# A third pair of PSUM banks for the convs of blocks 16 to 24, and the inverse-transform rounds spread to blocks 11 to 22

### What is the reference?

```python
h = group_norm(x)
xf = rfft2(h)[:, :32, :32]                 # 32 x 32 modes kept
of = complex_mlp(xf)                       # gelu(xf w1 + b1) w2 + b2, block-diagonal
h = irfft2(of, s=(192, 192)) + h + x
residual = h
feats = gelu(conv1x1(group_norm(h), fe_w, fe_b))
shared = sum(gelu(conv1x1(feats, shared_w[s], shared_b[s])) / 2 for s in range(2))
scores = gate_mlp(feats.mean(axis=(2, 3)))  # 16 experts
vals, idx = top_k(scores, 4)
wts = softmax(vals / 2.0)
out = shared + sum(wts[k] * gelu(conv1x1(feats, expert_w[idx[k]], expert_b[idx[k]])) for k in range(4))
return out + residual
```

### Which lines change?

Convs of blocks 16 to 24 take the pairs 0, 2 and 4 in turn instead of 0 and 2; the last batch does so from block 16 to its end. Each half waits for the gelu that last read its pair. Behind block 16 the first use of banks 4 and 5 waits for the images and for the gate's choice, and the first `srows` of the next image waits for the last gelu that reads them. The rounds move from behind blocks 11 to 18 to behind 11, 13, 15, 16, 18, 19, 21 and 22.

```diff
--- before.py
+++ after.py
@@ -67,7 +67,7 @@
 
 PARTS = ((0, 0, 0, KR), (1, 0, 1, MODES), (1, MODES, 0, MODES))
 LOADS_0, LOADS = 4 * len(PARTS) * 16, 8 * len(PARTS) * 16
-ROUND_AT = (11, 12, 13, 14, 15, 16, 17, 18)
+ROUND_AT = (11, 13, 15, 16, 18, 19, 21, 22)
 
 
 STEP_GROUPS = ((0, 1), (2, 3), (4, 5), (6, 7), (8,))
@@ -128,6 +128,29 @@
 
     b, i = divmod(m, BLOCKS)
     return b, i, *ORDER[i]
+
+
+FREE_FROM, FREE_TO = 16, 25
+
+
+def conv_banks():
+
+
+    banks, free, last = [], [], {}
+    for h in range(2 * B * BLOCKS):
+        b, i = divmod(h // 2, BLOCKS)
+        if FREE_FROM <= i < FREE_TO or (b == B - 1 and i >= FREE_FROM):
+            bank = (0, 2, 4)[(h - 2 * (b * BLOCKS + FREE_FROM)) % 3]
+        else:
+            bank = 2 * (h % 2)
+        banks.append(bank)
+        free.append(last.get(bank, -1) + 1)
+        last[bank] = h
+    return banks, free
+
+
+BANK_OF, GELUS_BEFORE = conv_banks()
+LAST_THIRD = [max(h for h in range(2 * (b + 1) * BLOCKS) if BANK_OF[h] == 4) for b in range(B)]
 
 
 def constants():
@@ -490,6 +513,8 @@
 
                 if v == 0:
                     pe.wait_ge(s_gall, (b + 1) * ROUNDS)
+                    if b:
+                        pe.wait_ge(s_gelu, OPEN + LAST_THIRD[b - 1] + 1)
                 pe.wait_ge(s_h, OPEN + b * PAIRS + v - behind)
                 for y, x, width, at in pieces(v):
                     for p, to in enumerate(halves):
@@ -621,10 +646,15 @@
                     w = w_sel[:, k, 0:C]
                     if n == 0:
                         pe.wait_ge(s_wsel[k], (b + 1) * 16)
-                pe.wait_ge(s_gelu, OPEN + 2 * m + c - 1)
+                h = 2 * m + c
+                if GELUS_BEFORE[h]:
+                    pe.wait_ge(s_gelu, OPEN + GELUS_BEFORE[h])
+                if i == FREE_FROM + 1 and c == 0:
+                    pe.wait_ge(s_h, OPEN + (b + 1) * PAIRS)
+                    pe.wait_ge(s_idx, b + 1)
                 for p, to in enumerate(halves):
                     for q, rows in enumerate(halves):
-                        i = mm(ps[to, 2 * c + q, :], w[rows, :], big_f[rows, v * PAIR + p * BANK:v * PAIR + (p + 1) * BANK], start=True, stop=True)
+                        i = mm(ps[to, BANK_OF[h] + q, :], w[rows, :], big_f[rows, v * PAIR + p * BANK:v * PAIR + (p + 1) * BANK], start=True, stop=True)
                 i.then_inc(s_conv, 1)
 
             pe.wait_ge(s_stw, OPEN + 2 * B)
@@ -746,7 +776,7 @@
                 bias = col(SB0 + k) if i < SBLOCKS else w_sel[:, k, C:C + 1]
                 act.wait_ge(s_conv, 2 * m + c + 1)
                 act.wait_ge(s_add, OPEN + m - YBUFS + 1)
-                a(y_buf[m % YBUFS][:, :, c, :], ps[:, 2 * c:2 * c + 2, :], ACT.Gelu, bias=bias).then_inc(s_gelu, 1)
+                a(y_buf[m % YBUFS][:, :, c, :], ps[:, BANK_OF[2 * m + c]:BANK_OF[2 * m + c] + 2, :], ACT.Gelu, bias=bias).then_inc(s_gelu, 1)
 
             for v in range(CHAINED, EARLY):
                 features(0, v, bank=2 + (v - CHAINED) % 2 * 4)
```

### What does the profiler show before the change?

The page is one execution under the profiler, slowest core; times in us unless marked ns, Lnnn a source line. Parts: engine busy times, 40 slices in busy tenths (PEclk is TensorE's granted clock), DMA queues, the critical chain, the costliest instruction groups (busy, mean ns, idle before and its releaser), DMA issues.

```text
span 1626.3 us, 43474 instructions
## 1 busy us (share of the span) xinstructions
PE 1487.1 (91%) x18000; PEld 632.0 (39%) x18000; DVE 1456.5 (90%) x1533; ACT 1294.9 (80%) x1487; POOL 81.9 (5%) x91
## 2 busy tenths in 40 slices
PE   4789999998999999999999999999999999999886
PEld 2344555555533333334334423433343334333211
DVE  3578777776899999999999899989999999999998
ACT  2344554444798999999999989998999999999997
POOL 2000000000010001000000100010001001000100
PEclk9899999999999999999999999999999999999999
DMA  9999999974825671874477257627752782575034
GB/s 202 225 239 238 227 236 238 237 184 124 167 41 148 173 148 32 208 187 75 102 183 189 29 137 202 148 39 184 179 107 65 183 221 34 132 188 151 5 104 129
DMA packets 202956, 245.55 MB, mean 151 GB/s; under 512 B 129800, under 2 KB 131152, under 8 KB 202800
## 3 DMA queue, kind: packets, MB, share of 16 engines
q1 hardware_dynamic: 200064, 236.15, 63.3%
q0 software_dynamic: 2736, 7.15, 1.4%
HBM read 161.46 MB, written 81.79 MB: 150 GB/s over the span
## 4 chain that ended last, share of the span: by engine, by line
PE 51%; ACT 22%; issue 20%; DVE 3%; DMA 2%; SPq 1%; POOL 1%; POOLq 0%; DVEq 0%; ACTq 0%; PEldq 0%
PE ps L627 32%; ACT y_buf L749 19%; PE ps L497 8%; PE ps L509 7%; DMA big_h<-x 1%; SPq L357 1%; PE ps L485 1%; ACT g_all L690 1%; DVE big_h L1010 1%; PE ps L457 1%; ACT big_f L695 1%; DVE g_all L851 0%; PE ps L467 0%; PE ps L536 0%; PE ps L563 0%
## 5 line engine op out<-in xcount | busy, mean ns | idle before, releaser
L749 ACT ACTIVATE y_buf<-ps,w_sel 128x1024 f32<-128x1024 f32 x576 | 621.1, 1113 | 67.5 <-PE ps L627 67.5
L1010 DVE SCALAR_TENSOR_TENSOR big_h<-y_buf,gate,big_h 128x2048 f32<-128x2048 f32 x287 | 664.8, 2348 | 4.5 <-ACT y_buf L749 2.4
L627 PE MATMUL ps<-big_f,w_sel 64*64 64x512 f32 x4608 | 597.6, 606 | 50.7 <-ACT y_buf L749 50.7
L1010 DVE SCALAR_TENSOR_TENSOR big_h<-y_buf,big_h 128x2048 f32<-128x2048 f32 x144 | 326.7, 2287 | 8.5 <-ACT y_buf L749 5.7
L749 ACT ACTIVATE y_buf<-ps,w_cols 128x1024 f32<-128x1024 f32 x288 | 312.6, 1113 | 21.1 <-PE ps L627 20.8
L627 PE MATMUL ps<-big_f,w_sh 64*64 64x512 f32 x2304 | 301.3, 601 | 17.0 <-ACT y_buf L749 16.9
L627 PEld LDWEIGHTS ps<-big_f,w_sel 64*64 64x64 f32 x4608 | 136.0, 132 | 410.0 <-ACT y_buf L749 303.2
L851 DVE CUSTOM_DVE_ANT_0 g_all<-big_h 128x576 f32<-128x576 f32 x256 | 177.8, 754 | 37.6 <-DMA big_h<-x 33.5
L860 DVE SCALAR_TENSOR_TENSOR big_h<-big_h,alpha,ps 128x1024 f32<-128x1024 f32 x144 | 183.6, 1275 | 11.3 <-PE ps L497 11.3
L695 ACT ACTIVATE big_f<-ps,febias 128x1024 f32<-128x1024 f32 x144 | 159.5, 1107 | 13.6 <-PE ps L509 13.6
L457 PE MATMUL ps<-big_h,c_by 64*64 64x384 f32 x1536 | 144.3, 507 | 28.2 <-DMA big_h<-x 27.1
(11 more groups left out here) (142 smaller groups left out, 694.6 us busy)
## 6 DMA issues: line engine op xcount, KB each, us to landing
big_h<-x SPq DMA_DIRECT2D x128, 576.0 KB, 21.5
big_h<-x SPq DMA_DIRECT2D x144, 512.0 KB, 7.5
out<-big_h SPq DMA_DIRECT2D x142, 512.0 KB, 6.0
modes_scratch<-big_f POOLq DMA_DIRECT2D x16, 256.0 KB, 8.3
big_h<-modes_scratch SPq DMA_DIRECT2D x64, 64.0 KB, 3.4
big_h<-modes_scratch SPq DMA_DIRECT2D x112, 32.0 KB, 3.4
modes_scratch<-big_f POOLq DMA_DIRECT2D x16, 128.0 KB, 8.6
w_sel<-p_experts SPq DMA_DIRECT2D x32, 32.5 KB, 1.8
```

The lines of the kernel that those rows point to most:

```text
L627: i = mm(ps[to, 2 * c + q, :], w[rows, :], big_f[rows, v * PAIR + p * BANK:v * PAIR + (p + 1) * BANK], start=True, stop=True)
L749: a(y_buf[m % YBUFS][:, :, c, :], ps[:, 2 * c:2 * c + 2, :], ACT.Gelu, bias=bias).then_inc(s_gelu, 1)
L1010: stt(hv, y_buf[m % YBUFS].rearrange("p q j n -> p q (j n)"), 0.5 if i < SBLOCKS else gate[:, k:k + 1], hv, MUL, ADD)\
```

### What were the times without the change?

| What | Value |
|---|---|
| timed runs | 1628.68, 1637.06, 1637.25 us (median 1637.06) |
| profiled execution, own time | 1627.98 us |
| its span | 1626.3 us |
| TensorE (matmul) busy | 1487.1 us, 91% |
| VectorE busy | 1456.5 us, 90% |
| ScalarE busy | 1294.9 us, 80% |
| gelus of the convs (L749) | 576 of experts, 288 shared, 1113 ns each |
| adds of the blocks (L1010) | 287 of 2348 ns, 144 of 2287 ns |
| copies behind the rounds (L690) | 64, median 808 ns |
| mean granted TensorE clock | 0.993 |

### What was predicted before the run?

The prediction took VectorE to bound the kernel where the change acts. Waits of 0.16 + 0.34 = 0.5 us a batch over seven batches gave 3.5 us of gain; likeliest 1633 us, from 1623 to 1641.

### Did it help?

Run time stayed within half a per cent, down by 0.49%.

The changed kernel takes 1622.32 us (median of 17 runs, 1619.24 to 1633.26), the one before 1629.06 us in as many runs. The ratio is 0.9951, with a 95% interval of 0.9929 to 0.9972: a gain of 0.5%, or about 8 us. Runs of either kernel fall into two groups some 8 us apart, so a median shifts with the number of runs in each (the two medians differ by 6.7 us), and the ratio is the better measure. The profiled execution took 1626.07 us, one of the longer ones of its kernel: its first add of a block starts at 433.43 us, against 427.92 us before, in a part that the change leaves alone. So stretches are compared by their length, not by where they stand.

The account below looks back on a forecast made before the run.

Parts of the forecast that it names:

- VectorE bounds the kernel: Blocks 18 to 25: VectorE's adds run back to back at 2.36 us each; ScalarE, at 2.33 us a block, is level.
- A third pair alone gives nearly nothing: Blocks 18 to 24: a third pair of banks only speeds up ScalarE, which waits for VectorE anyway; nearly no gain.
- Three of eight rounds are out of blocks 11 to 18: Blocks 11 to 18: fewer rounds remove VectorE's waits of 0.16 and 0.34 us, 0.5 us a batch.
- the wait of 0.16 us for the scores: VectorE's wait for the scores, among blocks 11 to 18: should go with the moved rounds, saving 0.16 us a batch.
- Its buffer of three blocks and the third pair carry that: Blocks 19, 21 and 22: a round each overloads ScalarE by some 1 us, which its buffer and third pair absorb.
- The wait of 0.93 us for the gate: Behind block 13, VectorE waits 0.93 us for the gate's matmul; it hangs on blocks 11 and 12 and stays.
- the load of x: Behind the last round: starts near 946 us instead of 934, lands at 953.5, before the first image at 956.3.
- The size: Whole kernel: 0.5 us a batch over seven batches, 3.5 us of gain, nothing in the last batch; likeliest 1633 us.

### Why was the prediction wrong?

The measured cause first: the third pair of banks gives the whole gain. With it alone the kernel took 1616.86 us against 1629.15 (ratio 0.9919), with the rounds shifted alone 1632.16 (ratio 1.0024), with both 1622.32 against 1629.06 (0.9951). The shift of the rounds takes back over a third of what the pair gives: by the ratios 8 of 13 us are left, and by the traces 7.4 of 11.4 (the 95% intervals of the two ratios overlap, the lengths of the batches do not: in those without a long wait for a load they are 149.94 to 150.03 us with both and 148.89 to 149.23 with the pair alone).

**"VectorE bounds the kernel" in blocks 18 to 25.** (The adds it read are those of 19 to 26, and 18.87 us is their row in the kernel before.) This step failed. The prediction took an unbroken row of eight adds in 18.87 us, 2.36 us each, for VectorE at its own pace. That pace is 2.26 us, as two adds in 4.61 us show where their gelus are done: 4.61 less 2.35 for one. In blocks 19 to 26 of the kernel before, the gelus paced the adds: each started 0.03 us after its gelu ended and 2.32 or 2.41 us after the add before it, and their joined row showed nothing of the 0.06 to 0.15 us of waiting in each. Taken one by one, two adds and the gelu that released the second, which ended at 943.39 + 1.11 = 944.50:

```profile
942.13 2.35 DVE L1010 SCALAR_TENSOR_TENSOR big_h<-y_buf,gate,big_h 128x2048 f32<-128x2048 f32 x1
943.39 1.11 ACT L749 ACTIVATE y_buf<-ps,w_sel 128x1024 f32<-128x1024 f32 x1
944.54 2.35 DVE L1010 SCALAR_TENSOR_TENSOR big_h<-y_buf,gate,big_h 128x2048 f32<-128x2048 f32 x1
```

The last batch has it at its plainest: 35 adds took 81.20 us with two pairs and 79.66 with three, with VectorE shown busy for 75.90 and 75.79 us of the same 76. ScalarE's rows told it: in the last batch of the kernel before each pair of gelus waited 0.20 us for TensorE and started 2.32 us after the one before.

```profile
1600.77 2.12 ACT L749 ACTIVATE y_buf<-ps,w_sel 128x1024 f32<-128x1024 f32 x2 [0.20 <-PE ps L627]
1603.10 2.12 ACT L749 ACTIVATE y_buf<-ps,w_sel 128x1024 f32<-128x1024 f32 x2 [0.20 <-PE ps L627]
```

In the Trainium skill, Perfetto Trace Analysis, DVE / Act Engine Instruction has the reported time of such an instruction end with the acknowledged write, while the next may begin to fetch once the first has executed. The trace agrees: an add reports 2.35 us and the next starts 2.26 us after it. So 0.09 us of wait fits between two adds without a gap. The same page, Identifying the Most-Contended Engine, has occupancy as a fair measure of VectorE's distance from its limit; here 75.90 of 76 us busy hid (81.20 - 79.66) / 81.20 = 1.9% of waiting. That is a small share, but it is all that the third pair had to take away there, and the measurement decides.

**"A third pair alone gives nearly nothing."** It follows from the first, and fell with it: two pairs let ScalarE start a block's gelus every 2.32 to 2.41 us, three let it go at 2.00 (14 gelus of seven blocks in 14.14 us). With the pair alone the adds of blocks 19 to 26 step 2.26 us, and the image behind them starts 1263.91 - 1245.81 = 18.10 us after the first of them, against 1258.02 - 1239.23 = 18.79 before.

**What the prediction did not count: the lead.** Lead is the time from the end of a block's last gelu to the start of its add. Without rounds and with three pairs, ScalarE at 2.00 us a block gains 0.26 us of lead on VectorE's 2.26 in each block. In the expert blocks with a next image both need nearly the same for two blocks (ScalarE 3.41 + 2.35 = 5.76 us, VectorE 3.45 + 2.26 = 5.71), so most of the lead lasts, until the shared convs of that image, where ScalarE needs 3.45 + 2.41 = 5.86 us for two blocks and VectorE 3.40 + 2.20 = 5.60. From the starts in the traces, for the same batch of each kernel (blocks 4 and 8 are of the next batch):

| lead, us, at | block 26 | block 53 | block 4 | block 8 |
|---|---|---|---|---|
| before | 0.03 | 0.62 | 0.16 | 0.03 |
| after | 0.48 | 1.07 | 0.62 | 0.10 |
| third pair alone | 1.55 | 2.07 | 1.62 | 1.10 |
| shift alone | 0.03 | 0.63 | 0.17 | 0.03 |

Where it is used up VectorE waits. The adds of the shared convs up to the gate's means, in the kernel before, in the changed one, and with the third pair alone:

```profile
1350.77 4.63 DVE L1010 SCALAR_TENSOR_TENSOR big_h<-y_buf,big_h 128x2048 f32<-128x2048 f32 x2
...
1356.55 4.70 DVE L1010 SCALAR_TENSOR_TENSOR big_h<-y_buf,big_h 128x2048 f32<-128x2048 f32 x2
1362.06 2.29 DVE L1010 SCALAR_TENSOR_TENSOR big_h<-y_buf,big_h 128x2048 f32<-128x2048 f32 x1 [0.81 <-ACT y_buf L749]
1365.56 0.17 DVE L1016 TENSOR_REDUCE gt<-gf_parts 128x1 f32<-128x18 f32 x1 [1.21 <-ACT big_f L695]
```

```profile
1351.79 4.49 DVE L1040 SCALAR_TENSOR_TENSOR big_h<-y_buf,big_h 128x2048 f32<-128x2048 f32 x2
...
1357.39 4.49 DVE L1040 SCALAR_TENSOR_TENSOR big_h<-y_buf,big_h 128x2048 f32<-128x2048 f32 x2
1362.63 2.29 DVE L1040 SCALAR_TENSOR_TENSOR big_h<-y_buf,big_h 128x2048 f32<-128x2048 f32 x1 [0.76 <-ACT y_buf L779]
1366.13 0.17 DVE L1046 TENSOR_REDUCE gt<-gf_parts 128x1 f32<-128x18 f32 x1 [1.21 <-ACT big_f L725]
```

```profile
1356.97 4.48 DVE L1040 SCALAR_TENSOR_TENSOR big_h<-y_buf,big_h 128x2048 f32<-128x2048 f32 x2
1361.38 1.27 DVE L890 SCALAR_TENSOR_TENSOR big_h<-big_h,alpha,ps 128x1024 f32<-128x1024 f32 x1
1362.57 6.69 DVE L1040 SCALAR_TENSOR_TENSOR big_h<-y_buf,big_h 128x2048 f32<-128x2048 f32 x3
1370.31 0.17 DVE L1046 TENSOR_REDUCE gt<-gf_parts 128x1 f32<-128x18 f32 x1 [1.06 <-ACT big_f L725]
```

Pairs of adds that took 4.63 and 4.70 us took 4.49 and 4.49 after the change. With the third pair alone the wait of 0.81 us is gone: three adds in one row of 6.69. From the first image behind block 26 to the next means it takes 107.54 us before, 107.10 after the change and 106.40 with the pair alone, in this batch. About half of the gain of a batch (0.44 of 0.95 us in the changed kernel) is made here, far from the blocks that the change touches.

**"Three of eight rounds are out of blocks 11 to 18", 0.5 us a batch.** Right for these blocks: with the shift alone the add of block 19 starts 24.04 us behind the gate's means instead of 24.55. In the changed kernel the wait of 0.16 us for the scores went, and the scores come 927.34 - 916.31 = 11.03 us behind the means instead of 924.12 - 912.84 = 11.28. Wrong in sum: ScalarE has the same eight copies up to block 22, and behind blocks 18, 19, 21 and 22 it needs 2.68 us where the add needs 2.26. With two pairs the shift costs 0.46 us a batch in all, by new waits of 0.36 us for gelus. With the third pair it costs about 0.9 us (149.94 against 149.0), since the copies eat the time in which ScalarE would build its lead: 0.48 us of it at block 26 of the changed kernel, 1.55 without the shift.

**"Its buffer of three blocks and the third pair carry that", the 1 us by which three rounds overload ScalarE.** The size was near, the carrying was not. The eight adds of blocks 19 to 26 up to the image behind them take 18.79 us before and 19.78 with the shift alone (0.99 more), 18.11 with the pair alone and 19.03 with both (0.92 more). The changed kernel waits 0.20 us ahead of the add of block 20 and 0.36 ahead of block 23, each behind a round. So its batch is 0.50 us shorter from the means to that image, the figure that was forecast for a batch, but by another sum: 0.74 gained up to block 19 and 0.24 lost behind it.

**The wait of 0.93 us for the gate, and the load of x.** Both right. The wait stayed at 0.93 in the changed kernel. With the pair alone it grew, to between 1.02 and 1.29 us in five of seven batches and 2.14 in one, as TensorE's first round waited for the load of the modes there; so there the loads begin to cost. Nothing was run to show what sooner loads would give. The load behind the last round was issued at 946.34 us and its image started at 959.15 without waiting for it; the one wait of over 1 us for a load, 1.45 us in one batch, was for a later step's.

**The size.** The prediction had 3.5 us of gain for the change; it was about 8, by the steps above. Its 1633 us rested as well on a median of three runs before, 1637.06, two of which lay over 1637; 17 runs put it at 1629.06. Had the 3.5 us been taken from that, the time would have been 1625.6, still some 3 us above the 1622.32 measured.

### What carries over to other kernels?

Take an engine's own pace from a stretch where its inputs lie ready, and compare start to start, not busy time: here 2.26 us against 2.32 to 2.41 us told which engine paced the loop, and a busy share of 99.9% did not. Where a producer on two buffers only just keeps up, a third one can be worth more than the waits shown, because the lead that it builds is spent at the next stretch where the producer is the slow one. Extra work for the producer belongs where it has lead to spend or the consumer waits for something else, not in the stretch where it could gain lead.

### What did the runs show of the hardware?

Reported times overlap on both engines: adds that report 2.35 us start 2.26 us apart, and of two gelus that report 1.11 us each, together 2.12, the second starts 1.01 us after the first. In the Trainium skill, ScalarE: Activation LUTs, What ACT_TABLE_LOAD costs has back-to-back activations overlap by about 93 ns; the 0.10 us here is close to it. In a longer run without waits (14 gelus in 14.14 us, with the third pair alone) they start 1.00 us apart, while the reported time of one grows from 1.14 to 1.19 us: a longer reported time is no slower pace. In this kernel two pairs of banks, with a gelu of 1.11 us and a matmul group of 1.09 us on each half, give 2.32 us a block: the way round one pair is the gelu, the group and two hand-overs, for which 2.32 - 1.11 - 1.09 = 0.12 us is left (an estimate, as matmul ends are modelled). With three pairs a block takes 2.00, which is ScalarE's own pace of two gelus.
